# Attention layer of a four-layer network: q, k and v projected by blocks of 128 channels and moved to their heads by DMA

## What was changed

In layer 0 q and k of an image are projected in 3 blocks of 128 channels, and v in two halves of four heads, in 20 units an image (`UNIT`), each over two steps (`UNIT_AT`), one image ahead. The halves of a block of q or k go into a buffer `split`, from which `move` sends the rows to their heads: 2 transfers for each piece of a head in the block for q, 4 for k, 60 an image, all issued by GpSimd on its own queue. The copies of k by GpSimd and the row of zeros before each head's scores are gone. The scores wait for all moves of the blocks that their head lies in, and the first half of the next block waits until the moves of the block before have read `split`. The last image is taken out of the loop, without work ahead. In layer 1 the halves of the padded image get a tensor of their own, one plane for each half, with a memset of its own.

```diff
-    QB = 4
     ER = 4
     WR = 4
-    UNITS = 6
     ROWS_OF = (0, 64)
-    MAXROW = D
+    MAXROW = 2 * D
+    SUMROW = D
     LEAD = 11
     BEHIND = 2
     FIRST = 14
-    UNIT_AT = (-12, -9, -6, -4, -1, 2)
+    BEGIN = -36
+    QUERY, KEY, VALUE = range(3)
+    UNIT = ([(s, 0, n) for s in (QUERY, KEY) for n in range(2)] + [(VALUE, 0, c) for c in range(4)]
+            + [(s, 1, n) for s in (QUERY, KEY) for n in range(2)] + [(s, 2, n) for s in (QUERY, KEY) for n in range(2)]
+            + [(VALUE, 1, c) for c in range(4)])
+    UNIT_AT = (28, 31, 34, 37, 40, 43, 45, 47, 50, 53, 56, 59, 62, 65, 78, 80, 82, 84, 86, 88)
+    UNITS = len(UNIT)
     OUT_AT = (71, 72, 73, 75, 76, 77)
-    JA = (2, 2, 2, 2, 1, 1)
-    PJA = sum(JA)
-    DUPS = 8
+    NORM_AT = 26
+    PIECES = [[(hd, max(P * j - D * hd, 0), min(P * (j + 1) - D * hd, D), max(D * hd - P * j, 0))
+               for hd in range(HEADS) if D * hd < P * (j + 1) and D * (hd + 1) > P * j] for j in range(G3)]
+    MOVES = [16 * 6 * len(pieces) for pieces in PIECES]
...
-        wqk = a.sb("wqk", [P, PAIRS, G3, 2, TP])
+        wqk = a.sb("wqk", [P, G3, 2, C])
...
-        q = a.sb("q", [TP, QB, 2, N], F16)
-        kh = a.sb("kh", [TP, QB, 2, N], F16)
-        kl = a.sb("kl", [TP, QB, 2, N], F16)
-        v = a.sb("v", [P, 2, NT, 2, TP], F16)
+        split = a.sb("split", [P, 2, 2, N], F16)
+        q = a.sb("q", [MAXROW + 1, HEADS, N], F16)
+        kh = a.sb("kh", [MAXROW + 1, HEADS, N], F16)
+        kl = a.sb("kl", [MAXROW, HEADS, N], F16)
+        v = a.sb("v", [P, NT, HEADS, TP], F16)
...
-            if unit < 4:
-                s, n = divmod(unit, 2)
+            if s != VALUE:
                 for g in ((0,), (1, 2))[part]:
-                    last = e.matmul(p_j[0:TP, :], wqk[:, t, g, s, :], h[:, g, n * HALF:(n + 1) * HALF], start=(g == 0), stop=(g == G3 - 1))
+                    last = e.matmul(p_j[:], wqk[:, g, s, j * P:(j + 1) * P], h[:, g, n * HALF:(n + 1) * HALF], start=(g == 0), stop=(g == G3 - 1))
             else:
-                for c in ((0, 1), (2, 3))[part]:
-                    for g in range(G3):
-                        px = (4 * (unit - 4) + c) * P
-                        last = e.matmul(p_j[:, c * 2 * D:(c + 1) * 2 * D], h[:, g, px:px + P], wv[:, g, t * 2 * D:(t + 1) * 2 * D],
-                                        start=(g == 0), stop=(g == G3 - 1))
+                px, half = (2 * n + part) * P, HEADS // 2 * D
+                for g in range(G3):
+                    last = e.matmul(p_j[:, part * half:(part + 1) * half], h[:, g, px:px + P], wv[:, g, j * half:(j + 1) * half],
+                                    start=(g == 0), stop=(g == G3 - 1))
...
-        def high(e, i, t, unit):
...
-                for hd, r in enumerate(ROWS_OF):
-                    e.copy(q[r:r + D, u, hd, cols], held[r:r + D, :]).then_inc(s_ja.sem, 1)
...
+        def high(e, i, unit):
...
+            if s != VALUE and n == 0 and (j or not isinstance(i, int)):
+                e.wait_ge(s_block[j - 1].sem, s_block[j - 1].at((i + (j > 0)) * MOVES[j - 1]))
+            e.wait_ge(s_jc.sem, s_jc.at(i * UNITS + unit + 1))
+            if s != VALUE:
+                e.copy(split[:, s, 0, n * HALF:(n + 1) * HALF], held).then_inc(s_ja.sem, 1)
...
+        def low(e, i, unit):
...
+                e.tensor_tensor(split[:, s, 1, cols], held, split[:, s, 0, cols], ALU.subtract).then_inc(s_jv.sem, 1)
...
-        def duplicate(e, i, t, unit):
-
-            u, n = t % QB, unit % 2
-            cols = slice(n * HALF, (n + 1) * HALF)
-            done = i * PJA + sum(JA[:unit + 1])
-            for sem, part in ((s_ja, kh), (s_jv, kl)):
-                e.wait_ge(sem.sem, sem.at(done))
-                e.sem_inc(sh["tick"], 1)
-                for hd, r in enumerate(ROWS_OF):
-                    e.tensor_copy(part[64 - r:64 - r + D, u, hd, cols], part[r:r + D, u, hd, cols]).then_inc(s_kd.sem, 1)
...
+        def move(e, i, s, j):
+
+            e.wait_ge(s_jv.sem, s_jv.at(i * UNITS + UNIT.index((s, j, 1)) + 1))
+            e.sem_inc(sh["tick"], 1)
+            for hd, d0, d1, r in PIECES[j]:
+                for part in range(2):
+                    rows = split[r:r + d1 - d0, s, part, :]
+                    if s == QUERY:
+                        e.dma_start(q[part * D + d0:part * D + d1, hd, :], rows).then_inc(s_block[j].sem, 16)
+                    else:
+                        for z in (0, D):
+                            e.dma_start((kh, kl)[part][z + d0:z + d1, hd, :], rows).then_inc(s_block[j].sem, 16)
 
...
-        def unit_at(m):
-
-            for t in range(PAIRS + 3):
+        def unit_at(m, end):
+
+            for ahead in range(0, 1 if end else 2):
                 for unit, r in enumerate(UNIT_AT):
-                    if m - 16 * t - r in (0, 1):
-                        return t + 1, unit, m - 16 * t - r
+                    if m - r + STEPS * (1 - ahead) in (0, 1):
+                        return ahead, unit, m - r + STEPS * (1 - ahead)
             return None
 
...
                     if c == 0:
-                        e.wait_ge(s_kd.sem, s_kd.at((b * PAIRS + k // 16 + 1) * DUPS))
-                        e.wait_ge(s_z0.sem, s_z0.at((b * HEADS + k // NT + 1) * 16))
+                        for j in sorted({D * hd // P, (D * hd + D - 1) // P}):
+                            e.wait_ge(s_block[j].sem, s_block[j].at((b + k // STEPS + 1) * MOVES[j]))
                     e.wait_ge(s_m.sem, s_m.at(at(b, STEPS, k)))
                     for n in range(2):
-                        last = e.matmul(p_x[:, n, :], q[:, u, hd, :].rearrange("r (p c) -> r p c", c=NT)[:, :, c],
-                                        kh[:, u, hd, n * HALF:(n + 1) * HALF], start=True, stop=True)
+                        last = e.matmul(p_x[:, n, :], q[0:MAXROW, hd, :].rearrange("r (p c) -> r p c", c=NT)[:, :, c],
+                                        kh[0:MAXROW, hd, n * HALF:(n + 1) * HALF], start=True, stop=True)
...
-                def slot(b, m):
+                def slot(b, m, end):
+                    done = unit_at(m - 3, end)
+                    if done and done[2] == 1 and UNIT[done[1]][0] != VALUE and UNIT[done[1]][2] == 1:
+                        move(e, b + done[0], *UNIT[done[1]][0:2])
                     k = m - 5 - BEHIND
-                    if k >= 0 and k % NT == NT - 1:
+                    if ends_head(k, end):
...
-                    if unit_at(m - 1) and unit_at(m - 1)[1] in (2, 3) and unit_at(m - 1)[2] == 1:
-                        pair, unit, _ = unit_at(m - 1)
-                        duplicate(e, b * PAIRS + pair, pair % PAIRS, unit)
-
-                for unit in (2, 3):
-                    duplicate(e, 0, 0, unit)
-                for m in range(UNIT_AT[0], FIRST):
-                    slot(0, m)
-                with e.Fori(0, B) as b:
+
+                for m in range(BEGIN, FIRST):
+                    slot(0, m, False)
+                with e.Fori(0, B - 1) as b:
                     for m in range(FIRST, FIRST + STEPS):
-                        slot(b, m)
+                        slot(b, m, False)
+                for m in range(FIRST, FIRST + STEPS):
+                    slot(B - 1, m, True)
 
...
+        halves = a.sb("halves", [P, 2, 2, PW, PW], F16)
...
-        hs = hp[:].bitcast(F16).rearrange("p s a (b t) -> p s a b t", t=2)
+        hs = halves[:].rearrange("p t s a b -> p s a b t")
...
-    w = i["L0_conv_w_qkv"].T.reshape(C, 3, PAIRS, 2, D)
-    qk = np.zeros((PAIRS, C, 2, 2, 64), f)
-    qk[..., 0:D] = w[:, 0:2].transpose(2, 0, 1, 3, 4)
-    t["a_wqk"] = qk.reshape(PAIRS, C, 2, 128)[..., 0:TP]
-    t["a_wv"] = w[:, 2].reshape(C, C)
+    w = i["L0_conv_w_qkv"].T.reshape(C, 3, C)
+    t["a_wqk"] = w[:, 0:2]
+    t["a_wv"] = w[:, 2]
```

More of the change, by code:

```diff
@@ L238, in layer0 @@
         s_h, s_pj, s_jc, s_ja, s_jv = (a.loop_sem(n) for n in ("h", "pj", "jc", "ja", "jv"))
+        s_block = [Sem(sem, 0) for sem in sh["blocks"]]
         s_x, s_m, s_t, s_e32, s_e, s_l, s_av = (a.loop_sem(n) for n in ("x", "m", "t", "e32", "e", "l", "av"))
-        s_row, s_z0, s_d2, s_rc, s_d3, s_d4, s_kd = (a.loop_sem(n) for n in ("row", "z0", "d2", "rc", "d3", "d4", "kd"))
+        s_row, s_d2, s_rc, s_d3, s_d4 = (a.loop_sem(n) for n in ("row", "d2", "rc", "d3", "d4"))
         s_oa, s_on, s_n, s_f, s_fo, s_st = (a.loop_sem(n) for n in ("oa", "on", "n", "f", "fo", "st"))
@@ L281, in _ @@
             def _(e):
-                for whole in (kh, v, q, kl, zr, pj, o):
+                for whole in (v, o):
                     e.memset(whole[:], 0.0).then_inc(s_fill.sem, 1)
[L284 to L288, removed]
+                e.wait_ge(s_fill.sem, s_fill.at(2))
+                e.memset(kh[MAXROW:MAXROW + 1, :, :], 1.0).then_inc(s_fill.sem, 1)
+                e.wait_ge(s_fill.sem, s_fill.at(3))
+                e.memset(v[:, :, :, SUMROW:SUMROW + 1], 1.0).then_inc(s_fill.sem, 1)
+                e.wait_ge(s_fill.sem, s_fill.at(4))
         def weights(e):
```

(179 more changed lines are left out.)

54 lines of the change are left out of this document (22 added, 32 removed).

## The program it belongs to

```python
qkv = jnp.einsum('oc,bchw->bohw', w_qkv, x)
q, k, v = jnp.split(qkv, 3, axis=1)
q, k, v = (to_heads(q), to_heads(k), to_heads(v))      # [B, 8, 1024, 48]
att = jnp.einsum('bhxd,bhyd->bhxy', q * scale, k)
att = jax.nn.softmax(att, axis=-1)
out = jnp.einsum('bhxy,bhyd->bhxd', att, v)
out = out.transpose(0, 1, 3, 2).reshape(B, C, H, W)
out = jnp.einsum('oc,bchw->bohw', w_proj, out) + b_proj[None, :, None, None]
```

## The kernel as it stood

| | |
|---|---|
| time, median of 3 runs (lowest to highest) | 6949.88 us (6949.5 to 6953.95) |
| profiled execution | 6961.99 us, span 6960.2 us |
| mean granted TensorE clock | 0.955 |
| layer 0 | about 0 to 2150 us of the span |
| window 400 to 600 us, inside layer 0 | PE 186.4, DVE 177.7, ACT 152.3, POOL 44.5 us busy; clock 0.98 |
| window 820 to 1070 us, inside layer 0 | 64 exponentials of a whole step, so 3.9 us a step |
| waits, 400 to 1400 us | ScalarE for turned scores 237.4 us, VectorE for scores 52.8 us |
| a 2 KB row written to `a_q` by DMA | 2.4 us from issue to landing |
| matmuls of layer 1 on the interleaved halves (L1744) | 1360 of 421 ns |
| matmuls of layer 0 on half-precision tiles (L490) | 382 to 386 ns |

### One profiled run, no edit

How to read it: one execution, slowest core, us unless ns; L and a number is a source line. 1 busy time by engine, 2 the same in 40 slices (tenths; PEclk the granted TensorE clock), 3 DMA queues, 4 the chain that set the end, 5 groups by cost and what they waited for, 6 DMA issues and landing times. The chain is left out here.

```text
span 6960.2 us, 127532 instructions
## 1 busy us (share of the span) xinstructions
PE 6208.9 (89%) x47896; PEld 4197.8 (60%) x47896; DVE 5077.9 (73%) x10322; ACT 4105.7 (59%) x5626; POOL 820.0 (12%) x580
## 2 busy tenths in 40 slices
PE   6999999999997898998989989899898996999798
PEld 3444544444453556884567855678555785555598
DVE  7878888888895778896788867888778885333333
ACT  4766766676671556885567855678556883111242
POOL 3211221121122101001011010110001100000000
PEclk9999999999998999999999999999999998999898
DMA  3001001001002544545454544445444553000598
GB/s 119 26 25 34 17 27 34 17 26 34 25 17 81 126 105 118 118 111 124 104 120 111 118 118 104 113 116 119 105 118 106 123 119 100 37 36 36 131 232 195
DMA packets 182887, 617.14 MB, mean 89 GB/s; under 512 B 56585, under 2 KB 65217, under 8 KB 139379
## 3 DMA queue, kind: packets, MB, share of 16 engines
q1 hardware_dynamic: 182179, 607.94, 35.0%
HBM read 541.71 MB, written 65.59 MB: 87 GB/s over the span
## 5 line engine op out<-in xcount | busy, mean ns | idle before, releaser
L2334 PE MATMUL b_p<-b_work,b_hkt 64*128 64x144 f32 (+37 forms) x27520 | 2110.8, 308 | 259.0 <-DVE b_acc L2205 146.2
L2334 PEld LDWEIGHTS b_p<-b_work,b_hkt 64*128 64x128 f32 x27520 | 1959.7, 194 | 491.0 <-DVE b_work L2280 273.6
L2280 DVE TENSOR_TENSOR b_work<-b_work 128x140 f32<-128x140 f32 (+26 forms) x5312 | 1616.4, 355 | 246.8 <-PE b_p L2334 189.3
L2175 ACT ACTIVATE b_work<-b_work,b_mcol 128x512 f32<-128x512 f32 (+6 forms) x1328 | 765.6, 648 | 1061.5 <-DVE b_work L2280 903.1
L539 ACT ACTIVATE a_ex<-a_p_t 128x1024 f32<-128x1024 f32 x526 | 538.3, 1023 | 473.9 <-PE a_p_t L471 470.4
L2179 ACT ACTIVATE b_work<-b_work,b_mrow 128x544 f32<-128x544 f32 (+6 forms) x1328 | 762.6, 646 | 0.0
L2205 DVE SCALAR_TENSOR_TENSOR b_acc<-b_p,b_dwc,b_acc 128x323 f32<-128x323 f32 (+14 forms) x1088 | 622.6, 575 | 187.6 <-PE b_p L2334 187.6
L606 DVE TENSOR_REDUCE a_nm<-a_p_x 128x1 f16<-128x1024 f32 x537 | 654.9, 1219 | 119.2 <-PE a_p_x L460 114.4
L1747 PE MATMUL b_p<-b_hp,b_ow 128*98 128x512 f32 x1568 | 727.3, 615 | 0.0
L612 DVE TENSOR_TENSOR a_el<-a_ex,a_eh 128x1024 f16<-128x1024 f32 x525 | 664.5, 1266 | 11.2 <-issue 7.6
L544 ACT CAST a_eh<-a_ex 128x1024 f16<-128x1024 f32 x526 | 550.0, 1046 | 55.2 <-ACT a_ex L539 3.1
(11 more groups left out here) (219 smaller groups left out, 6409.5 us busy)
## 6 DMA issues: line engine op xcount, KB each, us to landing
b_work<-sampling_positions SPq DMA_DIRECT2D x666, 512.0 KB, 6.5
d_win<-merged_kernels SPq DMA_DIRECT2D x192, 263.0 KB, 6.8
b_xin<-x SPq DMA_DIRECT2D x24, 1024.0 KB, 9.9
a_xr<-in_x SPq DMA_DIRECT2D x12, 1536.0 KB, 7.5
a_xh<-in_x SPq DMA_DIRECT2D x9, 1536.0 KB, 6.7
x<-a_xr SPq DMA_DIRECT2D x9, 1536.0 KB, 5.8
c_xs<-x SPq DMA_DIRECT2D x9, 1536.0 KB, 6.4
b_xr<-x SPq DMA_DIRECT2D x13, 1024.0 KB, 19.7
```

Of the source, the lines that this page charges most:

```text
L2175: last = e.activation(rx[:, u, xo[c]:xo[c + 1]].rearrange("p (a b) -> p a b", a=H), pp[:, b, 1, :].rearrange("p (a b) -> p a b", a=H)[:, : ...
L2280: e.tensor_tensor(S[:, k % NS, 0:(r1 - r0) * w].rearrange("p (a b) -> p a b", b=w), rx[:, u, xo[cc]:xo[cc + 1]].rearrange("p (a b) -> p a ...
L2334: last = e.matmul(G[:, a0 - top:z0 - top, c0 - left:c1 - left], hkt[64 * s:64 * s + 64, SIDE * cr + cc, :], S[64 * s:64 * s + 64, k % NS, ...
```

## Measured

New time over old: 0.9728, so faster.

The changed kernel takes 6760.5 us (6758.5 to 6760.7) where the kernel before took 6949.7 us (6936.5 to 6954.0) in the same runs: ratio 0.9728, 95% interval 0.9713 to 0.9742, so 189 us or 2.7% faster. The forecast was 6900 us.

What follows compares the result with a forecast made beforehand. Layer 0's steps were taken as limited mostly by TensorE; -88 (projections) - 10 (dummy steps) - 15 (layer 1) + 15 (prologue) + 48 (transfers) = -50 us, so 6900 us, between 6800 and 7030 us.

Steps and rivals of the forecast that it cites:

- the mechanism that it put first: Layer 0: steps of 3.9 us are limited mostly by TensorE, and the change takes projection work from it.
- TensorE's hold: Layer 0 projections: q and k save 10.3 us per image, v 5.5 us; 11 of 16 us reach the end, about 88 us.
- ScalarE's and VectorE's work: Layer 0: VectorE and ScalarE lose some 15 us each per image; no separate gain in the sum.
- The cost of the transfers: Layer 0, key block 1's 16 issues: ScalarE stalls 3 to 12 us per image; 6 us taken, 48 us in all.
- The work behind the last image: End of layer 0: dropping the dummy steps behind the last image gives about 10 us.
- Layer 1: Packed halves in layer 1 give perhaps 15 us.
- The prologue: Before layer 0's steps: a longer prologue costs 15 us.
- The strongest way to the other side: GpSimd takes about 2 us per issue: stall 27 us per image, 216 us in all, time near 7070 us.

## Review

### Why the prediction was right in its direction and wrong in its size

The change made the whole kernel 189 us faster (6949.7 to 6760.5 us); the forecast was 50 us, and the time lies below its range of 6800 to 7030 us. The direction was right, and so was the mechanism that it put first. The main cause, as far as one run shows it, is that the projections hold TensorE for less time: with that time alone put back, the last exponential of layer 0 started 83 us later and the kernel took 59 us more. With ScalarE and VectorE besides writing the high and low halves of q and k in two pieces, as before the change, it was 112 us later and 81 us more. The tensor with one plane for each half in layer 1 is worth nearly as much as the hold: with the halves interleaved again, the kernel took 50 us more. The third part is read from the traces and was not undone as a whole: the time from the start of the last image to layer 1 became 67 us shorter.

Two steps of the forecast failed. In the images before the last it put the waits that go away at nothing, and took the new wait for the moves (the transfers that send q and k to their heads) off in full: 5 us an image net, where 16.8 us were measured (mean of images 1 to 6). That is 79 us of the 152 us by which it fell short in the profiled executions (202 us faster). And it gave 10 us for the work behind the last image: 52 us of the 152 us. Layer 1 and the prologue make up the rest, 10 us each.

- **TensorE's hold.** Forecast: 16 us an image saved, of which 11 us reach the end. Right: a record of v holds it 0.163 us, as estimated, and with 15.6 us of hold an image put back, an image took 10.6 us more. The forecast's reason for the other 5 us, steps held by VectorE, was not tested; ScalarE's wait for the moves is 1.1 us an image shorter in that run (23.9 us instead of 32.8 us in 8 images), so part of the hold falls into it.
- **ScalarE's and VectorE's work.** The forecast said that both lose 15 us an image and gave nothing for it, without a reason. With TensorE's time put back, an image took 243.0 us; with two pieces as well, 246.5 us; before the change 249.3 us. So 3.5 us an image belong to the pieces, and only together with the hold: alone they cost 0.5 us an image, 12 us in all. (Three pieces, one more than before the change, took 96 us more; they fill ScalarE's step and say little of the change.) The last 2.8 us an image are not assigned; the copies of k that GpSimd no longer makes and the steps in which the projections and the normalising now stand were not tried.
- **The cost of the transfers.** Forecast: a stall of 6 us an image, 48 us in all, off the gain. The stall came at about that price: an issue took 0.50 us, ScalarE waited 4.1 us once an image, and TensorE behind it 3.6 us. But it was no net loss, because other waits went, and the forecast had no term for them. TensorE's own work, by the distance between starts, was 64 x 2.15 + 96 x 0.43 + 192 x 0.109 + 48 x 0.43 = 220.4 us an image (steps, q and k, v, output), and is 64 x 2.15 + 72 x 0.43 + 96 x 0.163 + 48 x 0.43 = 204.8 us. What an image took beyond that went from 28.9 to 27.7 us. The profile's busy time says the same: in images 1 to 6 TensorE was busy 1386.5 of 1495.7 us before and 1285.7 of 1394.7 us after, so it stood idle for 18.2 us an image both times. It no longer waits 3.0 us an image for the normalised image, and 2.1 us instead of 5.4 us for the sums of the weighing. Which part of the change removed these waits was not tried, nor a kernel without the stall.
- **The work behind the last image.** Forecast: 10 us for the steps on an image that isn't there. The trace of before has 526 exponentials for 512 steps, 61 us from the first one too many to the last; but dropping them exposes what they covered: from the last exponential to layer 1 it took 36 us, now 75 us. So behind the steps of the last image 25 us are gained. The other 42 us lie within these steps, and the forecast did not think of them: before, TensorE projected in them for the image that isn't there (some 47 of the 72 records of q and k beyond eight images, and 48 of the 96 of v). Some 17 of the 42 us are what every image gains. With TensorE's projections for that image put back alone, 30 us of its time, the last image took 11 us more; the rest of the 42 us, and the 25 us, were not tried by undoing the whole.
- **Layer 1.** Forecast: 15 us. With the halves interleaved again, the kernel took 6810.5 us, 50 us more, and the matmuls on them 421 ns where planes take 391 ns. In the two traces layer 1 gained only 25 us: some 21 us were lost again to TensorE's granted clock, see the last section.
- **The prologue.** Forecast: 15 us longer. Measured: 5 us to the first exponential.

The strongest way to the other side, 2 us for each issue on GpSimd's queue, did not happen (0.50 us). The time from the issue to the landing is another. The Trainium skill ("DMA: Bandwidth & Descriptors", Anatomy of one DMA) fits a transfer issued by GpSimd as 2.0 us plus its bytes at 436 GB/s: an estimate of 2.2 us for 96 KB. The trace agrees: the transfers of 96 KB landed after 2.4 to 2.6 us at the median.

### What to carry to other kernels

Where engines wait for one another in every step, work added to one engine costs as much as the others leave no room for, and averages of busy time hide it: writing each half in two pieces instead of one cost 0.5 us an image with TensorE's shorter projections and 3.5 us with the longer ones. Count the executions of a loop's instructions against what the work needs; 526 exponentials for 512 steps and 840 records of q and k for 768 were in the profile before the change, and stood for some 50 us (67 us less the 17 us of any image). Set a term for a new wait against all the waits of that engine, those that go as well as the one that comes: here a new one of 3.6 us an image left TensorE's idle time at 18.2 us.

### What the runs showed of the hardware that was not expected

- The time of layer 1 went with TensorE's granted clock, and that with what had run in layer 0, though layer 1's code was the same. Time in layer 1, and how much of it the trace shows at each of the clock's two levels (us):

  | | layer 1 | at 2.4 GHz | at 1.2 GHz |
  |---|---|---|---|
  | planes: the changed kernel | 3649 | 3202 | 447 |
  | three pieces; two pieces | 3650; 3651 | 3205; 3202 | 445; 449 |
  | the ninth image's projections put back | 3634 | 3209 | 425 |
  | TensorE's hold put back; with two pieces | 3624; 3620 | 3209; 3219 | 416; 401 |
  | interleaved: the kernel before | 3673 | 3270 | 403 |
  | the changed kernel, interleaved again | 3694 | 3239 | 455 |

  With planes the time at 2.4 GHz is the same within 17 us, and the time at 1.2 GHz makes the difference. The runs with more work for TensorE in layer 0 have less of it. It is no chance of one trace: over four executions each, the mean granted clock was 0.947 to 0.948 in the changed kernel and 0.950 to 0.954 with the hold put back, alone or with two pieces. Why is open.
- Half-precision matmuls of 512 columns took 30 ns longer when their moving operand (the one that streams through, here the image) lay at every second element (421 and 391 ns).
- While the tail drains, the granted clock is low. Busy time by window (PE, PEld, DVE, ACT, POOL, then clock, DMA share, GB/s) in the changed kernel:

```profile
1720.00:1920.00 200.00, 178.98 (x708) 87.92 (x706) 162.26 (x156) 142.17 (x155) 30.28 (x26) 0.97 0.12 33
1920.00:1993.00 73.00, 29.42 (x68) 12.20 (x67) 22.36 (x57) 2.56 (x5) 16.65 (x9) 0.72 0.27 93
```

  TensorE had been busy for 179 us of 200 us and then for 29 us of 73 us; the clock went from 0.97 to 0.72, a mean of its two levels, 1.2 and 2.4 GHz (0.5 and 1).
- VectorE's subtraction that makes `a_el` takes 1.21 us, but 2.63 us beside GpSimd's product (timeline of the changed kernel):

```profile
1806.65 2.36 POOL L570 TENSOR_TENSOR a_o<-a_osum,a_denb 48x1024 f32<-48x1024 f32 x1
...
1807.46 2.63 DVE L602 TENSOR_TENSOR a_el<-a_ex,a_eh 128x1024 f16<-128x1024 f32 x1
```

  It ends 1.08 us after GpSimd's, about as long as it takes by itself. The Trainium skill ("SBUF — State Buffer", Who interferes with whom) says that a VectorE instruction with two inputs in SBUF contends with a GpSimd instruction that reads SBUF, for an exclusive lock. The trace agrees: the subtraction took 1.4 us longer.
